# Load order of values and first experts, and plain loads with VectorE sums in place of accumulating loads at the end of an attention and mixture-of-experts layer

### What is the reference?

```python
xn = layernorm(x)                                   # over the 128 channels
# attention, over the heads of one token
Q, K, V = (xn @ W.T).reshape(b, s, 16, 8)           # for each of Wq, Wk, Wv
scores = einsum('bshd,bstd->bsht', Q, K) / sqrt(8)
attn = softmax(scores)
a = einsum('bsht,bstd->bshd', attn, V).reshape(b, s, 128) @ Wfc.T
# experts
g = softmax(xn @ Wg + bg)
h = relu(einsum('btc,ech->bteh', xn, W1) + b1)
y = einsum('bteh,ehc->btec', h, W2) + b2
top, idx = top_k(g, 2)
f = sum(take_along_axis(y, idx) * softmax(top))     # over the two chosen experts
return x + a + f
```

### Which lines change?

Four things are changed. ScalarE does the gate's third exponential before the value loads of chunk 1, and issues each chunk's value loads four before and four after the chunk's first exponential. SyncE loads the first four experts' weights as soon as the experts of the tiles are known, while the scatters run, and loads the rows of two tiles ahead of `metas`; VectorE does the ReLU of the first tile before the slot weights. At the end SyncE loads `ybuf` plainly, in eight sets, into the memory of the values, and VectorE adds both choices; the accumulating loads of GpSimd are gone. Tokens are numbered so that each partition holds 32 consecutive ones, and the two results of a token lie side by side in `ybuf`.

```diff
--- before.py
+++ after.py
@@ -50,7 +50,8 @@
 WP = HID + HB + HID + DM
 FILL_ROWS = 7
 FILLS = BLOCKS // FILL_ROWS
-SETS = NC // 2
+SETS = NC
+SET = NT // SETS
 
 
 def build(nc, x, wqT, wkT, wvT, wfcT, wpack, wg, bg, slots, ybuf, qkv, o_heads, out):
@@ -123,6 +124,7 @@
 
         free = xrow[:].rearrange("p t c -> p (t c)")
         hT = free[:, 0:RING * HB * ST].rearrange("p (r j n) -> p r j n", r=RING, j=HB)
+        y_of = vb[:].rearrange("p b n d x -> p (b n d x)")[:, 0:TOP * NT * DM].rearrange("p (t k c) -> p t k c", k=TOP, c=DM)
         zeros = xg[:].rearrange("p r n c -> p (r n c)")
 
         scratch = wb[:].rearrange("p r n -> p (r n)")
@@ -218,7 +220,9 @@
         y_sum = sem("y_sum")
         ys_ready = sem("ys_ready")
         y_out = sems("y_out", RING)
-        y_added = sems("y_added", SETS)
+        y_in = sems("y_in", SETS)
+        y_half = sem("y_half")
+        y_added = sem("y_added")
         stored = sem("stored")
 
         def at_least(eng, s, v):
@@ -235,8 +239,9 @@
 
             return sum(blocks(w)[1] for w in range(u % RING, u, RING))
 
-        x_v = x.rearrange("(t p) c -> p t c", p=P)
-        out_v = out.rearrange("(t p) c -> p t c", p=P)
+        x_v = x.rearrange("(p t) c -> p t c", p=P)
+        out_v = out.rearrange("(p t) c -> p t c", p=P)
+        ybuf_v = ybuf[0:NY].rearrange("(p t k) c -> p t k c", p=P, k=TOP)
         slots_v = slots.rearrange("(n p) c -> p n c", p=P)
         slots_f = slots.rearrange("(p n) c -> p (n c)", p=P)
 
@@ -308,30 +313,42 @@
                     load_queries_and_keys(m + 3)
                 if later < NC:
                     write_head(later, 2)
+            def load_slots(u):
+                r, (at, n) = u % RING, blocks(u)
+                at_least(sp, xg_tr, u - RING + 1)
+                sp.dma_start(xg[:, r, 0:n], slots_v[:, at:at + n, 0:DM]).then_inc(xg_in[r], 16)
+
+            def load_weights(u):
+                r, (at, n) = u % RING, blocks(u)
+                e = sp.value_load(eid_i[0:1, at:at + 1], min_val=0, max_val=E - 1)
+                at_least(sp, y_sum, u - RING + 1)
+                sp.dma_start(wb[:, r, :], wpack[bass.ds(e, 1), :, :].rearrange("a p n -> (a p) n")).then_inc(wb_in[r], 16)
+
+            sp.wait_ge(eid_ready, 1)
+            sp.wait_ge(slot_ready, 1)
+            for u in range(RING):
+                load_weights(u)
             write_outputs(NC - 2)
             gather_outputs(NC - 2)
-
-            def load_tile(u):
-                r, (at, n) = u % RING, blocks(u)
-                e = sp.value_load(eid_i[0:1, at:at + 1], min_val=0, max_val=E - 1)
-                at_least(sp, xg_tr, u - RING + 1)
-                sp.dma_start(xg[:, r, 0:n], slots_v[:, at:at + n, 0:DM]).then_inc(xg_in[r], 16)
-                at_least(sp, y_sum, u - RING + 1)
-                sp.dma_start(wb[:, r, :], wpack[bass.ds(e, 1), :, :].rearrange("a p n -> (a p) n")).then_inc(wb_in[r], 16)
-
-            sp.wait_ge(eid_ready, 1)
             sp.wait_ge(routed, 16 * TOP * NT)
+            load_slots(0)
+            load_slots(1)
             sp.dma_start(metas[:], slots_v[:, :, DM:ROW]).then_inc(metas_in, 16)
-            for u in range(RING):
-                load_tile(u)
+            load_slots(2)
+            load_slots(3)
             write_outputs(NC - 1)
             gather_outputs(NC - 1)
             for u in range(RING, NU):
-                load_tile(u)
-
+                load_slots(u)
+                load_weights(u)
+
+            for u in range(NU - RING, NU):
+                sp.wait_ge(y_out[u % RING], 16 * (blocks_out(u) + blocks(u)[1]))
             for n in range(SETS):
-                sp.wait_ge(y_added[n], 16 * TOP)
-                sp.dma_start(out_v[:, 2 * n * TB:2 * (n + 1) * TB, :], xt[:, 2 * n * TB:2 * (n + 1) * TB, :]).then_inc(stored, 16)
+                sp.dma_start(y_of[:, SET * n:SET * (n + 1)], ybuf_v[:, SET * n:SET * (n + 1)]).then_inc(y_in[n], 16)
+            for n in range(SETS):
+                sp.wait_ge(y_added, n + 1)
+                sp.dma_start(out_v[:, SET * n:SET * (n + 1), :], xt[:, SET * n:SET * (n + 1), :]).then_inc(stored, 16)
             sp.wait_ge(stored, 16 * SETS)
 
         @block.gpsimd
@@ -464,7 +481,7 @@
             pool.wait_ge(const0, 3)
             g.affine_select(out=upper[:], in_=ones[:], compare_op=ALU.is_gt, fill=0.0, base=0,
                             pattern=[[1, P]], channel_multiplier=-1).then_inc(const, 1)
-            g.iota(xrow[:, :, ROW - 1], [[P, NT]], base=0, channel_multiplier=1, **exact).then_inc(const, 1)
+            g.iota(xrow[:, :, ROW - 1], [[TOP, NT]], base=0, channel_multiplier=TOP * NT, **exact).then_inc(const, 1)
             g.iota(eidx[:], [[1, E]], base=0, channel_multiplier=0, **exact).then_inc(const, 1)
             g.iota(pair_of[:], [[1, (BLOCKS + 1) // SH], [0, SH]], base=0, channel_multiplier=0, **exact).then_inc(const, 1)
             g.iota(single_of[:], [[-1, BLOCKS]], base=BLOCKS - 1, channel_multiplier=0, **exact).then_inc(const, 1)
@@ -486,17 +503,6 @@
                 for n in range(n_blk):
                     pool.indirect_dma_start(out=ybuf, out_offset=bass.IndirectOffsetOnAxis(ap=dst_of[:, at + n:at + n + 1], axis=0),
                                             in_=ys[:, u % RING, n, :], in_offset=None).then_inc(y_out[u % RING], 16)
-            for u in range(NU - RING, NU):
-                pool.wait_ge(y_out[u % RING], 16 * (blocks_out(u) + blocks(u)[1]))
-
-            pool.wait_ge(fc_added, NC)
-            for k in range(TOP):
-                for n in range(SETS):
-                    if k > 0:
-                        pool.wait_ge(y_added[n], 16 * k)
-                    tiles_, rows = slice(2 * n * TB, 2 * (n + 1) * TB), slice(k * N + 2 * n * CH, k * N + 2 * (n + 1) * CH)
-                    pool.dma_start(xt[:, tiles_, :], ybuf[rows].rearrange("(t p) c -> p t c", p=P), accum_op=ALU.add).then_inc(y_added[n], 16)
-
         @block.scalar
         def _(act):
             act.dma_start(wgs[:], wg).then_inc(gate_in, 16)
@@ -525,12 +531,12 @@
                 for k in range(3):
                     stage_head(m, k)
 
-            def load_values(m):
+            def load_values(m, some=range(REGIONS)):
                 b = m % 2
                 at_least(act, pv, m - 1)
                 act.wait_ge(written[m % STAGES], 48 * (m // STAGES + 1))
                 v_v = qkv[m, 2].rearrange("(b t d x) -> b t d x", b=REGIONS, t=H, d=HD)
-                for n in range(REGIONS):
+                for n in some:
                     row = 32 * (n % 4) + 16 * (n // 4)
                     act.dma_start(vb[row:row + H, b, n, 0:HD, :], v_v[n]).then_inc(v_loaded[b], 16)
 
@@ -561,12 +567,13 @@
             exps(0, 0)
             stage_heads(AHEAD)
             exps(0, 1)
-            load_values(1)
             act.wait_ge(gexp_in, 3)
             nc.scalar.activation(gm[:, 4, :], gm[:, 3, :], ACT.Exp).then_inc(gexp, 1)
+            load_values(1, range(0, 4))
             for k in range(1, NC):
                 later = k + AHEAD
                 exps(k, 0)
+                load_values(k, range(4, REGIONS))
                 if later < NC:
                     stage_head(later, 0)
                     if k == 1:
@@ -577,7 +584,7 @@
                 if later < NC:
                     stage_head(later, 2)
                 if k + 1 < NC:
-                    load_values(k + 1)
+                    load_values(k + 1, range(0, 4))
 
             def copy_slots(u):
                 act.wait_ge(xg_tr, u + 1)
@@ -813,7 +820,7 @@
                 v.tensor_reduce(signed, weighted[:], AX.X, ALU.add).then_inc(meta, 1)
                 dve.wait_ge(meta, 2)
                 v.scalar_tensor_tensor(weight, signed, -1.0, signed, ALU.mult, ALU.max).then_inc(meta, 1)
-                v.tensor_scalar(second, signed, 0.0, float(N), ALU.is_lt, ALU.mult).then_inc(meta, 1)
+                v.tensor_scalar(second, signed, 0.0, 1.0, ALU.is_lt, ALU.mult).then_inc(meta, 1)
                 v.scalar_tensor_tensor(empty, signed, 0.0, empty_row[:], ALU.is_equal, ALU.mult).then_inc(meta, 1)
                 dve.wait_ge(meta, 5)
                 v.tensor_tensor(second, second, empty, ALU.add).then_inc(meta, 1)
@@ -831,9 +838,9 @@
                     last = v.tensor_scalar(ys[:, r, n, :], ys[:, r, n, :], slot_of[:, 2, at + n:at + n + 1], None, ALU.mult)
                 last.then_inc(ys_ready, 1)
 
+            hidden(0)
             slot_weights()
             dve.wait_ge(dst_ready, 1)
-            hidden(0)
             add_attention(NC - 2)
             for u in range(1, NU):
                 hidden(u)
@@ -841,6 +848,12 @@
                 if u == 3:
                     add_attention(NC - 1)
             outputs(NU - 1)
+            for n in range(SETS):
+                tiles_ = slice(SET * n, SET * (n + 1))
+                dve.wait_ge(y_in[n], 16)
+                v.tensor_tensor(xt[:, tiles_], xt[:, tiles_], y_of[:, tiles_, 0], ALU.add).then_inc(y_half, 1)
```

(20 more changed lines are left out.)

### What did one profiled run look like?

The page is one execution under the profiler, slowest core; times in us unless marked ns, Lnnn a source line. Parts: engine busy times, 40 slices in busy tenths (PEclk is TensorE's granted clock), DMA queues, the critical chain, the costliest instruction groups (busy, mean ns, idle before and its releaser), DMA issues.

```text
span 351.3 us, 10168 instructions
## 1 busy us (share of the span) xinstructions
PE 263.6 (75%) x4245; PEld 223.5 (64%) x4245; DVE 158.4 (45%) x402; ACT 75.8 (22%) x173; POOL 184.3 (52%) x210
## 2 busy tenths in 40 slices
PE   0399886998998988740599999999999999920000
PEld 0356724776777867730499999999999999920000
DVE  3997453463548745520345445444454454520000
ACT  1135222221300101000123233243243243200000
POOL 6887052457777777771025455446446446358400
PEclk9999655999985869965599999999999999975555
DMA  6997798569786465419967688788788778219998
GB/s 200 384 313 142 158 160 175 85 163 231 170 237 181 137 173 148 122 56 53 297 191 239 220 247 256 246 240 266 231 251 266 240 242 273 98 37 123 179 189 225
DMA packets 103326, 68.89 MB, mean 196 GB/s; under 512 B 64512, under 2 KB 90624, under 8 KB 103280
## 3 DMA queue, kind: packets, MB, share of 16 engines
q1 hardware_dynamic: 87728, 52.52, 56.6%
q0 software_dynamic: 12640, 13.35, 17.2%
q10 hardware_dynamic: 2912, 2.37, 2.8%
HBM read 43.61 MB, written 24.61 MB: 194 GB/s over the span
## 4 chain that ended last, share of the span: by engine, by line
PE 51%; POOL 19%; issue 9%; DMA 7%; DVE 4%; ACTq 2%; SPq 2%; ACT 1%; POOLq 0%
PE ps L995 19%; PE ps L1004 18%; POOL slots L380 17%; PE ps L870 6%; DMA xt<-ybuf 3%; ACTq L535 2%; PE ps L985 2%; PE ps L859 2%; PE ps L885 2%; DMA wb<-in_wpack 1%; DVE xrow L638 1%; DMA xt<-in_x 1%; SPq L318 1%; PE ps L902 1%; PE ps L853 1%
## 5 line engine op out<-in xcount | busy, mean ns | idle before, releaser
L487 POOL DMA_INDIRECT ybuf<-ys,dst_of x71 | 68.0, 957 | 86.7 <-DVE ys L831 72.6
L380 POOL DMA_INDIRECT slots<-xrow,slot x64 | 62.2, 972 | 22.5 <-issue 22.5
L995 PE MATMUL ps<-xgT,wb 128*128 128x256 f32 (+1 forms) x320 | 70.8, 366 | 1.1 <-DMA wb<-in_wpack 1.1
L1004 PE MATMUL ps<-wb,xrow 128*128 128x128 f32 x568 | 69.8, 275 | 0.0
L1004 PEld LDWEIGHTS ps<-wb,xrow 128*128 128x128 f32 x568 | 66.6, 192 | 0.7
L995 PEld LDWEIGHTS ps<-xgT,wb 128*128 128x128 f32 x320 | 54.6, 194 | 7.7 <-DMA wb<-in_wpack 1.5
L593 ACT ACTIVATE xrow<-ps,wb 128x256 f32<-128x256 f32 (+1 forms) x80 | 31.6, 446 | 82.8 <-PE ps L995 82.8
L803 DVE TENSOR_SCALAR xrow<-ps,wb 128x256 f32<-128x256 f32 (+1 forms) x80 | 32.6, 450 | 33.0 <-PE ps L995 33.0
L885 PE MATMUL ps<-qk 32*32 32x64 f32 x2048 | 41.1, 289 | 4.3 <-issue 4.1
L885 PEld LDWEIGHTS ps<-qk 32*32 32x32 f32 x2048 | 33.6, 138 | 15.0 <-issue 13.2
L902 PE MATMUL ps<-vb,etz 128*32 128x72 f32 x1024 | 35.6, 303 | 8.2 <-issue 5.0
(11 more groups left out here) (131 smaller groups left out, 191.2 us busy)
## 6 DMA issues: line engine op xcount, KB each, us to landing
wb<-in_wpack SPq DMA_DIRECT2D x40, 578.0 KB, 4.6
qkv<-stage SPq DMA_DIRECT2D x24, 256.0 KB, 4.5
slots<-xg SPq DMA_DIRECT2D x1, 4795.0 KB, 19.0
qk<-qkv SPq DMA_DIRECT2D x32, 128.0 KB
xt<-ybuf POOLq DMA_DIRECT2D x8, 512.0 KB, 11.7
xg<-slots SPq DMA_DIRECT2D x31, 128.0 KB, 4.7
xt<-in_x SPq DMA_DIRECT2D x4, 512.0 KB, 7.4
vb<-qkv ACTq DMA_DIRECT2D x64, 32.0 KB
```

What stands on the lines that cost most here:

```text
L380: pool.indirect_dma_start(out=slots, out_offset=bass.IndirectOffsetOnAxis(ap=slot[:, k, t:t + 1], axis=0), in_=xrow[:, t, :], in_offset=No ...
L487: pool.indirect_dma_start(out=ybuf, out_offset=bass.IndirectOffsetOnAxis(ap=dst_of[:, at + n:at + n + 1], axis=0), in_=ys[:, u % RING, n, ...
L995: mm(p_h[j][:, 0:n], wb[:, r, w1_at + j * P:w1_at + (j + 1) * P], xgT[:, r, 0:n], start=True, stop=True).then_inc(h_mm, 1)
L1004: last = mm(p_y[u % 2][:, n * DM:(n + 1) * DM], hT[:, r, j, n * P:(n + 1) * P], wb[:, r, w2_at + j * DM:w2_at + (j + 1) * DM], start=(j == ...
```

### How fast was the old version?

| what | value |
| --- | --- |
| median of 3 runs | 352.78 us (351.75 to 354.31) |
| the profiled execution | 353.16 us, span 351.3 us |
| busy share PE / VectorE / ScalarE / GpSimd | 75% / 45% / 22% / 52% |
| PE busy from 190 to 310 us | 119.72 of 120 us, granted clock 1.00 |
| row scatters (L380), first and last issue | 77.86 and 158.34 us, 64 in all |
| last attention matmuls; last normalise on VectorE | end at 152.9; at 155.2 us |
| PE's third expert tile (L995), first matmul | 180.08 us |
| last scatter to `ybuf` issued / landed | 312.97 / 315.2 us |
| metas load, issue to landing | 7.8 us |
| rate in the 40 slices | highest 384 GB/s (slice with the zero fill of `slots`, 3.8 KB pieces); 179, 189, 225 in the last three |

### Did it help?

Run time went down by 7.2%.

The changed kernel took 327.65 us (median of 4 runs, 325.88 to 329.12) against 353.11 us (4 runs, 351.75 to 354.31): ratio 0.9278, 95% interval 0.922 to 0.9336, 25.5 us less. The forecast was 331 us, from 326 to 338. The profiled execution has a span of 324.1 us and took 325.88 us; its granted clock is 0.890 on average, against 0.846.

What follows compares the result with a forecast made beforehand. Three stretches were taken to bound the kernel: front, middle and end. From 352.8 us it took 8 (front and middle), 13.5 (end) and 0.5 (larger x loads), giving 331 us, range 326 to 338.

Steps and rivals of the forecast that it cites:

- the three places: Front until the first row scatter, middle until the third expert tile, end after the last scatter: gains 3.4, 8 (with front), 13.5 us.
- the term for the new end: After the last scatter: plain loads and stores 16.5 us plus about 6 us, 22.5 us against 36 us, gain 13.5 us.
- a loss of 2 us: Middle, expert tiles: about 2 us of the gain lost to a low clock after TensorE's pause.
- a gain of 0.5 us: Loads of x: larger pieces may give 0.5 us.
- The front: Until the first row scatter: ScalarE's two value-load stalls shrink by 1.4 and 2 us, 3.4 us together.
- The middle: First expert matmul near 160, not 171.35; third tile near 170, not 180; gain with the front 8 us.
- The way to the other side: Late value loads push attention's end to about 178 us, plain loads stay at 190 GB/s: about 356 us; slower-by-over-1% chance 0.01.

### Why was the prediction right, and where a term was off?

The forecast was 331 us, 21.8 us less than before; measured were 327.65 us, 25.5 us less. The direction, the three places and the mechanisms held; the term for the new end was 3.4 us too long, a loss of 2 us didn't come, and a gain of 0.5 us wasn't there.

**Main cause: the end of the kernel.** Of the 27.2 us that the span lost, 17.0 are behind the last landing of expert results: 36.1 us before, 19.1 after. Most of the difference is the kind of the loads: accumulating loads issued by GpSimd gave way to plain loads issued by SyncE and sums on VectorE. With the accumulating loads put back, in contiguous pieces of 4 KB, the kernel took 337.7 us and its end 30.0 us; with plain loads in pieces of 512 B to 1 KB it took 329.2 us and its end 20.9 us. At nearly the same busy share of the DMA engines (1.06 and 1.07; 1.01 to 1.04, as the profile counts it), accumulating loads of 4 KB pieces moved 206 to 211 GB/s, and plain loads with the stores beside them 339 to 412 GB/s; in the old kernel, in pieces of 512 B, it was 174 to 178 at a share of 1.43 and 1.44. In the old end the stores also began only 19.4 us behind the loads, after the second round; now they begin after 5.4 us and share the time with the loads. That order explains little by itself: with the accumulating loads put back in 4 KB pieces the DMA engines' time in the end was 27.3 us, against 17.2 us, and their share was 1.05 to 1.07 in each 5 us from 310 to 330 us, so the time is in the transfers and not in gaps between them. Nor is GpSimd's queue slow as such: the row scatters in it, which write plainly, moved 353 GB/s of their DMA time, the accumulating loads of 4 KB pieces some 193. Plain loads from GpSimd were not run, so this last step rests on scatters.

The Trainium skill, DMA: Bandwidth & Descriptors, section SWDGE vs HWDGE vs iDMA, says that accumulating during a DMA is only to be had from GpSimd, and plain transfers go from SyncE or ScalarE. The kernels here are built that way; the rates beside it are this case's. The same page's Specifications put the HBM limit of one core at about 358 GB/s, half of what a stack gives to its two cores. Here one core ran, and 412 GB/s were measured over 5 us, loads and stores together, so the measured rate decides.

**The term that was off: 22.5 us for the new end.** It was summed as 16.5 us of transfers at 384 GB/s and 6 us for the first landing, the last sums and the last store. The transfers are enough to set the end: with one of the two sums left out it took 18.8 us, and with both 18.7 to 19.1 us in four traces. But the first landing and the last store are themselves part of the 6.3 MB, so most of their time was counted twice. The first sum starts 4.0 us behind the first load's issue and the span ends 4.2 us behind the last sum, yet the DMA engines' time was 17.2 of the 19.1 us, at 329 GB/s over the whole end. 19.1 less 16.4 (6.3 MB at 384 GB/s) leaves 2.7 us beside the transfers, not 6.

**The front was right.** The forecast took 3.4 us from two stalls in which ScalarE issued value loads, 4.19 and 4.31 us long. From the first score maxima to the first row scatter the time fell from 33.2 to 30.0 us (30.4 on average in the six traces with the new order). The sum held better than its two terms: 1.8 us were gained up to ScalarE's copy of the token counts (20.2 us behind the first score maxima before, 18.4 after), where 1.4 were forecast, and 1.4 behind it, where 2 were. With ScalarE's old order put back alone, both stalls returned (4.34 and 4.39 us), the stretch took 34.0 us, and the kernel 330.3 us.

**The middle was right in its times and wrong in its loss.** The first expert matmul was forecast near 160 us and the third tile near 170; they started at 159.87 and 169.79, against 171.35 and 180.08 before. The forecast took off 2 us for the low clock behind TensorE's pause. The clock was low there: the granted clock was 0.57 from 160 to 165 us (so for most of it the lower level, 1.2 GHz, in place of 2.4), and the first tile's matmuls took 3.75 us, not the 1.97 of a later tile. It had been 0.59 already from 150 to 155 us, before the pause and with TensorE busy throughout, so the pause is not shown to be its cause. And the old kernel's first tile had been as slow (3.78 us), so against it nothing was lost there. In the changed kernel the third tile waits for VectorE, and VectorE for `metas` (8.2 us on the way), so TensorE had that time to spare. In the run with the accumulating loads put back in 4 KB pieces, which has the same middle, the granted clock happened to be 1.00 from 160 to 175 us, and it needed 15.73 us from the last scatter to the third tile, the changed kernel 15.88. With front and middle together the third tile came 10.3 us sooner, not 8: 3.2 and 5.9 us in the two stretches, and 1.2 us that the change doesn't explain (0.6 ahead of the first score maxima, 0.6 in the row scatters). TensorE carried it through: up to the last landing it took 135.2 us, 135.1 before.

**In the middle, the gains of the parts don't add up.** From the last row scatter to the third tile it took 20.7 us with the weights loaded late again, behind the scatters and two of them ahead of `metas` (kernel 333.8 us), 21.4 us with `metas` ahead of the first rows again (330.8 us), 21.7 before and 15.9 with both changed. With `metas` first, TensorE had no gap between the first tile's start and the third tile and ran part of it at a granted clock of 0.50; there the low clock did stand in the way.

**The 0.5 us for larger x loads is not there.** VectorE's first score maxima came at 43.98 to 45.23 us in the six traces with large pieces, 44.6 on average, and at 44.48 and 44.68 in the two with small ones.

**The way to the other side did not come.** It had the split value loads delay attention until 178 us and plain loads no faster than 190 GB/s, for 356 us, a sum that it doesn't work out. The loads and stores of the end moved 329 GB/s. Attention's last operation on VectorE ended at 157.4 us, against 155.2 before, though the scatters ended 4.4 us sooner; it was not in the way of the first tile's ReLU at 163.66. On TensorE attention ended at 155.15, 3.5 us before the first rows' transposes at 158.66, which waited for the load; before, that pause was 16.7 us. What delays attention stays open: from the first score maxima to its last operation on VectorE it took 110.5 us before and 113.4 in the changed kernel, 113.4 with the weights loaded late, 117.3 with ScalarE's old order, and 111.7 to 116.2 in three traces whose code is the same up to there, the changed kernel's among them. So neither the early weights nor the split accounts for it alone.

### What carries over to other kernels?

Where several transfers add into the same tile, compare their rate with that of plain loads and sums on an idle vector engine: here the accumulating loads moved 50 to 60% as much per busy time, and the sums that replaced them ran under the transfers: with half of them left out, the end was as long (18.8 us, against 18.7 to 19.1). When summing a pipelined end, take the bytes once and add only what is outside them. A part undone alone can cost nearly the gain of the whole stretch, so single tests of parts are not to be added up; and what a slow clock costs is read from the wait that ends last, not from the engine's own longer matmuls.

### What did the runs show that was not expected?

- The chain of waits put the whole end, from 309.08 to 319.9 us, on VectorE, which had pauses of 0.02 us only. With half of its work left out the end took 18.8 us, within the 18.7 to 19.1 us of four traces with all of it: two resources of nearly equal length stood side by side, 1.33 us of sums and about 1.3 us of transfers per set.
- With x in pieces of 4 KB the weight loads that ScalarE issues beside them landed later: 8.2 to 10.2 us after their issue for queries, keys and values, against 5.5 to 6.9 us before and 5.6 to 7.1 us with small pieces in the new kernel. The x loads themselves kept their median of 7.4 us.
- The early weight loads raised the traffic between 140 and 145 us to 384 GB/s, from 73 in the kernel before, while the row scatters ran, and GpSimd's issue of each scatter kept its 0.96 us.
